# The last batches of a quantised gated feed-forward block: residual add of one batch on ScalarE and GpSimd, and the order of rounding and limits in the last quantiser

### What does this kernel compute?

```python
scale = cond @ norm_w.T + 1.0
ms = jnp.mean(x * x, axis=-1, keepdims=True)
h = x * (scale[:, None, :] * jax.lax.rsqrt(ms + EPS))
u = h @ up_w.T
val, gate = jnp.split(u, 2, axis=-1)
h = val * jax.nn.gelu(gate, approximate=False)
hq = h + jax.lax.stop_gradient(act_quant(h) - h)      # round to 8 bits, scale of the row's largest value
wq = down_w + jax.lax.stop_gradient(weight_quant(down_w) - down_w)   # -1, 0, 1 times one scale
y = hq @ wq.T
return y + x

def act_quant(x):
    scale = 127.0 / jnp.clip(jnp.max(jnp.abs(x), axis=-1, keepdims=True), 1e-05, None)
    return jnp.clip(jnp.round(x * scale), -128.0, 127.0) / scale
```

### What was edited?

Rows of `BEFORE` leave their bank by ScalarE (`y_scale`: times the row's scale, into the staging tile), and GpSimd adds `x` in place. VectorE has no output of `BEFORE` left in the end part. In the quantiser of `LAST` the rounding comes first and leaves f16 values, and the limits follow, in f16, on VectorE for all pairs. Pairs 1, 3 and 5 are rounded on ScalarE (before: 1, 3, 5, 7); VectorE limits a pair two steps after it was scaled. TensorE's row tiles 2 and 3 of `BEFORE` wait for ScalarE's `y_scale` of tiles 0 and 1.

```diff
-    STAGED_AT = {0: 0, 1: 1, 3: 2, 5: 3}
+    ROUNDED_ON_ACT = [1, 3, 5]
...
             for t in range(TT):
-                store_y(BEFORE, t)
+                sp.wait_ge(yb_done, t + 1)
+                sp.dma_start(out_v[BEFORE, :, t, :], ystage[:, t % 2, :]).then_inc(ystage_free[t % 2], 16)
                 if t + 2 < TT:
                     load_xres(BEFORE, t + 2)
             for t in range(TT):
-                sp.wait_ge(y_done, TT * LAST + t + 1)
+                sp.wait_ge(y_done, TT * BEFORE + t + 1)
...
+            for t in range(TT):
+                pool.wait_ge(yb_scaled, t + 1)
+                pool.wait_ge(xres_loaded[t % 2], 32 * BEFORE + 16 * (t // 2 + 1))
+                pool.tensor_tensor(ystage[:, t % 2, :], ystage[:, t % 2, :], xres[:, t % 2, :], ALU.add).then_inc(yb_done, 1)
...
-                act.wait_ge(qe_clipped, i + 1)
+                act.wait_ge(q_scaled, PAIRS * LAST + (i + 1))
                 act.activation(pair, pair, ACT.Copy, bias=MAGIC).then_inc(qe_magic, 1)
 
             def q_round(i):
-                act.wait_ge(qe_magic, (i + 1) // 2)
+                act.wait_ge(qe_magic, ROUNDED_ON_ACT.index(i) + 1)
                 act.activation(q_of(LAST, i), h_tiles(LAST, 2 * PAIR_ORDER[i], 2), ACT.Copy, bias=-MAGIC)\
-                    .then_inc(qe_ready_act, 1)
+                    .then_inc(qe_rounded_act, 1)
+            def y_scale(t):
+
+                act.wait_ge(dq_ready, BEFORE + 1)
+                act.wait_ge(y_psum, TT * BEFORE + (t + 1))
+                act.wait_ge(ystage_free[t % 2], 32 * BEFORE + 16 * (t // 2 + 1))
+                act.activation(ystage[:, t % 2, :], Y[t % 2][:, :], ACT.Copy, scale=dq[:, t:t + 1]).then_inc(yb_scaled, 1)
 
...
-            for i in range(1, PAIRS, 2):
+            y_scale(0)
+            y_scale(1)
+            for i in ROUNDED_ON_ACT:
                 add_magic(i)
                 q_round(i)
+                if i == ROUNDED_ON_ACT[0]:
+                    y_scale(2)
+                    y_scale(3)
...
+            def qe_round(i):
+                dve.wait_ge(q_scaled, PAIRS * LAST + (i + 1))
+                dve.tensor_scalar(q_of(LAST, i), h_tiles(LAST, 2 * PAIR_ORDER[i], 2), MAGIC, MAGIC, ALU.add, ALU.subtract)\
+                   .then_inc(qe_rounded, 1)
             def qe_clip(i):
-                pair = h_tiles(LAST, 2 * PAIR_ORDER[i], 2)
-                dve.wait_ge(q_scaled, PAIRS * LAST + (i + 1))
-                dve.tensor_scalar(pair, pair, QMAX, QMIN, ALU.min, ALU.max).then_inc(qe_clipped, 1)
-
-            def qe_round(i):
-                dve.wait_ge(qe_clipped, i + 1)
-                dve.tensor_scalar(q_of(LAST, i), h_tiles(LAST, 2 * PAIR_ORDER[i], 2), MAGIC, MAGIC, ALU.add, ALU.subtract)\
-                   .then_inc(qe_ready, 1)
+
+                if i in ROUNDED_ON_ACT:
+                    dve.wait_ge(qe_rounded_act, ROUNDED_ON_ACT.index(i) + 1)
+                else:
+                    dve.wait_ge(qe_rounded, i + 1 - sum(j < i for j in ROUNDED_ON_ACT))
+                dve.tensor_scalar(q_of(LAST, i), q_of(LAST, i), QMAX, QMIN, ALU.min, ALU.max).then_inc(qe_ready, 1)
 
...
-            for i in range(PAIRS + 1):
-                if i < PAIRS:
-                    q_scale(LAST, i)
-                if i in STAGED_AT:
-                    staged_out(BEFORE, STAGED_AT[i])
-                if i < PAIRS:
-                    qe_clip(i)
-                if i > 0 and i % 2:
-                    qe_round(i - 1)
+            for i in range(PAIRS):
+                q_scale(LAST, i)
+                if i not in ROUNDED_ON_ACT:
+                    qe_round(i)
+                if i >= 2:
+                    qe_clip(i - 2)
+            for i in range(PAIRS - 2, PAIRS):
+                qe_clip(i)
...
                     pe.wait_ge(q_ready, PAIRS * b + PAIRS)
-                    if t >= 2:
+                    if t >= 2 and isinstance(b, int) and b == BEFORE:
+                        pe.wait_ge(yb_scaled, t - 1)
+                    elif t >= 2:
                         pe.wait_ge(y_done, TT * b + (t - 1))
...
-                if i % 2:
-                    pe.wait_ge(qe_ready_act, i // 2 + 1)
-                else:
-                    pe.wait_ge(qe_ready, i // 2 + 1)
+                pe.wait_ge(qe_ready, i + 1)
```

More of the change, by code:

```diff
@@ L312, in gated_ffn_program @@
         q_ready = sem("q_ready")
-        qe_clipped = sem("qe_clipped")
         qe_magic = sem("qe_magic")
+        qe_rounded = sem("qe_rounded")
+        qe_rounded_act = sem("qe_rounded_act")
         qe_ready = sem("qe_ready")
-        qe_ready_act = sem("qe_ready_act")
         y_psum = sem("y_psum")
         y_done = sem("y_done")
+        yb_scaled = sem("yb_scaled")
+        yb_done = sem("yb_done")
         xres_loaded = [sem(f"xres_loaded{i}") for i in range(2)]
```

### What did one profiled run look like?

How to read it: one execution, slowest core, us unless ns; L and a number is a source line. 1 busy time by engine, 2 the same in 40 slices (tenths; PEclk the granted TensorE clock), 3 DMA queues, 4 the chain that set the end, 5 groups by cost and what they waited for, 6 DMA issues and landing times.

```text
span 820.6 us, 17515 instructions
## 1 busy us (share of the span) xinstructions
PE 770.3 (94%) x6385; PEld 636.2 (78%) x6385; DVE 616.1 (75%) x890; ACT 428.6 (52%) x997; POOL 250.9 (31%) x313
## 2 busy tenths in 40 slices
PE   5788887987999999999999999999999999999987
PEld 4677776875778897789878887789868987888853
DVE  5889798889854896389846895489657994589577
ACT  4677565564544664355543654355535654445523
POOL 4477777343421232112221232123211232111100
PEclk9999999999999999999999999999999999999999
DMA  4546662745455255443456154535545245505512
GB/s 142 208 133 205 192 213 119 295 156 166 177 184 184 65 197 182 136 173 134 149 179 228 53 194 142 187 114 179 170 163 179 94 175 185 186 32 195 187 52 77
DMA packets 34507, 130.88 MB, mean 159 GB/s; under 512 B 3224, under 2 KB 3744, under 8 KB 34464
## 3 DMA queue, kind: packets, MB, share of 16 engines
q1 hardware_dynamic: 34448, 130.30, 47.1%
q10 hardware_dynamic: 16, 0.00, 0.0%
HBM read 110.89 MB, written 19.40 MB: 159 GB/s over the span
## 4 chain that ended last, share of the span: by engine, by line
PE 73%; DVE 5%; DMA 2%; issue 1%; POOL 1%; ACT 1%; SPq 0%; DVEq 0%; POOLq 0%; ACTq 0%
PE A L1003 11%; PE A L1006 11%; PE A L1005 11%; PE Y L1055 11%; PE B L1006 8%; PE B L1003 8%; PE B L1005 8%; DMA xin<-in_x_dram 2%; DVE h L801 1%; PE X L971 1%; DMA dwb<-in_L_cond_down_w_dram 1%; PE X L1043 1%; DVE h L816 0%; DVE mpart L780 0%; DVE wst L848 0%
## 5 line engine op out<-in xcount | busy, mean ns | idle before, releaser
L1003 PE MATMUL A<-xT,wslots 128*128 (+1 forms) x1024 | 282.2, 276 | 14.8 <-ACT snapC L571 8.5
L1005 PE MATMUL A<-xT,wslots 128*128 (+1 forms) x1024 | 282.2, 276 | 0.0
L1006 PE MATMUL A<-xT,wslots 128*128 (+1 forms) x1024 | 282.1, 275 | 0.0
L475 POOL TENSOR_TENSOR snapC<-snapC 128x256 f32<-128x256 f32 x128 | 101.1, 790 | 463.5 <-ACT snapC L571 462.9
L1005 PE MATMUL B<-xT,wslots 128*128 (+1 forms) x768 | 210.2, 274 | 0.0
L1003 PE MATMUL B<-xT,wslots 128*128 (+1 forms) x768 | 210.2, 274 | 0.0
L1006 PE MATMUL B<-xT,wslots 128*128 (+1 forms) x768 | 210.2, 274 | 0.0
L767 DVE SCALAR_TENSOR_TENSOR h<-h,c_all,g 128x512 f32<-128x512 f32 (+1 forms) x128 | 108.3, 846 | 118.7 <-ACT g L594 117.9
L1003 PEld LDWEIGHTS A<-xT,wslots 128*128 128x128 f16 x1024 | 101.2, 99 | 30.9 <-ACT snapC L571 9.8
L1005 PEld LDWEIGHTS A<-xT,wslots 128*128 128x128 f16 x1024 | 101.2, 99 | 15.1
L1006 PEld LDWEIGHTS A<-xT,wslots 128*128 128x128 f16 x1024 | 101.3, 99 | 12.7
(11 more groups left out here) (128 smaller groups left out, 920.1 us busy)
## 6 DMA issues: line engine op xcount, KB each, us to landing
wslots<-w_scratch SPq DMA_DIRECT2D x84, 896.0 KB, 4.7
w_scratch<-wslots SPq DMA_DIRECT2D x12, 896.0 KB, 4.6
wst<-in_L_cond_up_w_dram SPq DMA_DIRECT2D x16, 512.0 KB, 6.2
xin<-in_x_dram SPq DMA_DIRECT2D x8, 1024.0 KB, 7.3
dwb<-in_L_cond_down_w_dram SPq DMA_DIRECT2D x16, 512.0 KB, 4.5
wst<-in_x_dram SPq DMA_DIRECT2D x28, 256.0 KB, 5.4
out_dram<-wst SPq DMA_DIRECT2D x28, 256.0 KB, 5.2
xin<-in_x_dram SPq DMA_DIRECT2D x4, 256.0 KB, 5.1
```

Of the source, the lines that this page charges most:

```text
L475: pool.tensor_tensor(snapC[:, s % 2, 0:H], snapC[:, s % 2, 0:H], snapC[:, s % 2, H:T], ALU.add)\
L1003: pe.matmul(into, high, xh, start=(start and kp == 0), stop=False, skip_group_check=not start)
L1005: pe.matmul(into, high, xl, start=False, stop=False, skip_group_check=not start)
L1006: mm = pe.matmul(into, low, xh, start=False, stop=last, skip_group_check=not start)
```

### How long did it take before?

| what | value |
|---|---|
| time, median of 3 runs (range) | 823.17 us (820.63 to 823.93) |
| profiled execution: its time / its span | 822.39 us / 820.6 us |
| busy over the span: TensorE, VectorE, ScalarE, GpSimd | 94%, 75%, 52%, 31% |
| from 794.4 to 801.3 us: busy TensorE, VectorE, ScalarE, GpSimd | 6.86, 6.87, 2.11, 0.00 us |
| from 801.3 to 811.8 us: the same | 10.50, 10.40, 4.70, 0.00 us |
| VectorE's first `q_scale` of `LAST` starts | 792.41 us |
| VectorE's last rounding (L820) ends | 811.90 us |
| the limits in f32 on VectorE (L816), mean of 8 | 688 ns |
| ScalarE's second step of the last pair (L604) ends | 813.48 us |
| last matmul ends / last store issued by | 817.23 us / 818.45 us |

### What happened to the run time?

Run time stayed within half a per cent, down by 0.45%.

| | before | after |
|---|---|---|
| median of 9 runs (range) | 823.02 us (820.63 to 824.24) | 819.86 us (816.38 to 820.61) |
| profiled execution: time / span | 822.39 / 820.6 us | 818.25 / 816.4 us |
| scale transposes of `LAST` start | 791.77 us | 791.26 us |
| from there to the end of the span | 28.83 us | 25.14 us |

The ratio after to before is 0.9955, 95% interval 0.9938 to 0.9973: 0.45% faster, or 3.7 us (the two medians differ by 3.16 us, which the interval covers). The single times of one kernel spread by up to 4.2 us, in good part because of what lies ahead of the end part: in the traces of this study the scale transposes (L1049 before, L1070 after) start anywhere from 791.3 to 795.9 us. So the experiments are judged by the last row of the table, the stretch from these transposes to the end of the span. It is 3.69 us shorter (28.83 less 25.14).

A forecast was written before the change was run, and what follows sets the result against it. TensorE was taken to bound the kernel where the change acts, but for two gaps: 2.07 + 1.75 = 3.8 us off 823.17 gives 819.3 us, range 817.2 to 821.6.

The forecast's parts named there:

- two idle times of TensorE: End part: 2.07 us before row tile 2 of the last but one batch and 1.75 us before the last two pairs, both to go.
- that GpSimd's adds would hardly touch VectorE: VectorE's chain in the end part: steps beside GpSimd stretch far less than whole adds, as in the main loop (738 against 688 ns).
- 0.7 us to spare at pair 5: Second gap, before the last pairs: pair 5 ready near 807.2 us, TensorE wants it at 807.9.
- Pair 5 was forecast ready 15.43 us: VectorE's quantiser of the last batch: pair 5 ready near 807.2 us on the old trace's clock.
- The 4.1 us that the forecast named: Rival: three adds of 1.6 us each stop VectorE fully, pair 5 4.1 us late; with slower limits 824 us; slower: chance 0.05.
- the main loop's mean of 0.50 us: VectorE's chain for the last batch: eight limits of 0.50 us each.
- overlap of 0.07 us: VectorE's chain for the last batch: some 0.07 us overlap for each step, taken off the summed step times.
- an estimate of 1.58: GpSimd's adds for the last but one batch: twice 790 ns each; with their stores they end near 806 us, off the path.
- ScalarE's bank copies: Last but one batch: a scaled copy takes 680 ns, so tile 0's bank is free near 789 us, tile 1's near 792.7.
- VectorE's chain from its first scaling to its last limit: Last batch's quantiser: eight scalings, five roundings and eight limits, less overlaps, near 15.8 us.
- the forecast time of 808.2 us: End of VectorE's chain for the last batch, which reached 811.9 us before; pairs 6 and 7 ready by then, wanted at 809.7.
- The tail behind the last matmul: End of the program, behind the last matmul: it stays, with no gain counted.

### Why was the prediction right, and where it missed?

Forecast was 819.3 us, 3.8 us less than before, from two idle times of TensorE that would vanish (2.07 us until VectorE had emptied a bank, 1.75 us until ScalarE had rounded the last pairs). Measured were 819.86 us and a ratio of 0.9955 (0.9938 to 0.9973). The stretch from the last scale transposes to the end of the span went from 28.83 to 25.14 us.

**The main cause is what was forecast: TensorE bounds the end of the program, and it no longer waits in the two places.** By the starts of its matmuls, the two waits cost 2.23 and 1.92 us before; after, one new wait cost 0.46 us. That is 3.69 us less, the whole difference of the stretch. Putting the first wait back alone shows it too: with row tile 2 of the last but one batch held until VectorE's first rounding had ended and nothing else changed, TensorE stood idle for 2.38 us there and the stretch was 27.26 us, 2.12 of the 3.69 us lost. With only the new order of rounding and limits, and the banks still emptied by VectorE, the first wait stayed (2.07 us), the second was gone, and the stretch was 26.93 us.

**That the sum came so close is in part luck.** It added the idle times as the timeline's brackets give them, 3.82 us, where the starts of the matmuls show 4.15 us lost, and it put the new wait of 0.46 us at nothing. The two errors nearly offset each other. With the adds cut to 4 of 512 columns, which takes the new wait away, the stretch was 4.10 us shorter than before and not 3.8.

**The step that missed: that GpSimd's adds would hardly touch VectorE.** The forecast had named the danger and dismissed it because roundings in the main loop took 738 ns on average against 688 for like steps elsewhere, and it trusted 0.7 us to spare at pair 5, the sixth of the eight pairs of hidden tiles. In the changed kernel one rounding took 0.94 instead of 0.69 us and one f16 limit 1.14 instead of 0.42, 0.97 us together. Pair 5 was forecast ready 15.43 us after the start of the scale transposes. It came at 16.39 (first of three limits, 807.23 + 0.42 less 791.26), and TensorE lost 0.46 us there. With the adds cut it came at 15.42 us (808.77 + 0.42 less 793.77), the wait went, and the stretch was 24.73 us. So the delay at pair 5 is the adds' doing. The 4.1 us that the forecast named for the case that every add stops VectorE for its whole length did not come either: of the three adds in VectorE's chain two held a step, for 0.25 and 0.72 us.

The forecast's 15.43 us hides two errors that offset each other. Its limits, at the main loop's mean of 0.50 us, took 0.42 where no add was running, and its overlap of 0.07 us from step to step was about 0.05 (with the adds cut, 15.66 us of steps up to pair 5 took 14.78 us, over 18 seams).

The trace of before already held the warning, which the mean had hidden. Its rows for the loop's rounding (L806) and its f16 limit (L811) give the count, then shortest, median and longest in ns:

```profile
L806 DVE TENSOR_SCALAR q<-h x56: 693/694/1493, 164.5 to 756.0; 128x1024 f16<-128x1024 f32 x51, 128x1024 f16 x5
```

```profile
L811 DVE TENSOR_SCALAR q<-q x56: 426/427/1139, 165.2 to 756.7; 128x1024 f16<-128x1024 f16 x56
```

The median step is not held at all, and the longest is held by 0.8 and 0.7 us. These are GpSimd's holds: the rounding of 1493 ns started at 207.53 us, 0.09 us into a GpSimd step of 1.04 us, and ended at 209.03, 0.55 us after that step. A mean of 738 says how often a step meets GpSimd, not what it costs when it does.

**The two parts are not worth their sum of waits, and the forecast did not ask.** With only the bank outputs moved to ScalarE and GpSimd, and the order of limits and rounding as before, no gain showed: two comparisons gave 0.9985 (0.9963 to 1.0006) and 1.0002 (0.9986 to 1.0018), and the stretch was 30.07 and 30.03 us. TensorE started row tile 2 early and ran into a VectorE that GpSimd had slowed (three steps of 0.69 us took 0.94, 1.04 and 1.76), so it waited three times, 3.68 us in all by its starts against 4.15 before. Its last matmuls then ran partly at the lower clock and took 1.69 us longer. With the adds cut to 4 columns in that same kernel one wait of 1.85 us was left, the stretch was 26.70 us and the ratio 0.9959 (0.9942 to 0.9976). So the early bank is worth 1.79 us (26.93 less 25.14) behind the new quantiser, and without it no gain was seen: VectorE's shorter chain is what pays for GpSimd's adds.

Smaller terms: the adds took 1.27 us each once VectorE had started its quantiser, 1.68 for the first, against an estimate of 1.58; ScalarE's bank copies 683 ns against 680; VectorE's chain from its first scaling to its last limit 16.42 us (791.90 to 808.32) against 15.8, and 15.45 with the adds cut. That it ended near the forecast time of 808.2 us is owed to its start, which lay 0.51 us earlier than in the trace of before. The tail behind the last matmul was the same within 0.1 us.

### What carries over to other kernels?

When work moves from VectorE to GpSimd, count what GpSimd's instructions take from VectorE's steps that start beside them, by the longest and the median of such a step in the trace and not by its mean. Where an engine is fed by another with little to spare, removing its first wait can just move the wait, as it did here until the feeder's chain was made shorter too. For a gain of half a per cent, compare a stretch between two fixed events in the traces: the parts ahead of it moved the single times by 4 us.

### What did the runs show of the hardware?

VectorE's rounding and limit steps did not slow down in proportion beside a GpSimd add. Each that started during an add of 512 columns finished soon after the add's end: 0.55 us (794.10 against 793.55) and, in the kernel that only moved the bank outputs, 0.55 us (803.90 against 803.35) for the steps of 0.69 us, and 0.27 us (799.60 against 799.33) for the step of 0.42. That is little less than their own length, so they had hardly begun before. In the main loop of the kernel before it is the same: the nine roundings that took over 0.75 us all ended 0.55 us after a GpSimd step, and the nine limits that took over 0.8 us 0.28 to 0.29 us after one. GpSimd's power step over 4 columns (L448) did not hold them: five roundings of 0.69 us ran inside such steps, one from 280.70 to 281.39 us inside 280.09 to 281.43. The scalings of 1.21 us, with one input in PSUM, kept their length beside the adds of 512 columns.

The Trainium skill, SBUF — State Buffer, section "Who interferes with whom", says that of a VectorE step in a two-port mode and a GpSimd instruction whichever comes first gets the shared pair of ports for its whole length, and the other waits. By that rule the trace agrees: the limit of 0.42 us that started 0.40 us into an add took 1.14 us and ended only after the add. The roundings that ran unheld inside GpSimd steps over 4 columns do not fit a hold for the whole length, and there the measurement decides. Which mode VectorE's steps ran in no trace shows.

TensorE's granted clock fell for a part of the time to the lower of its two levels (1.2 GHz) under the last matmuls in both profiles of the kernel that only moved the bank outputs (0.59 from 817.3 to 820.4 us in one, 0.68 from 814.0 to 816.5 us in the other), after idle times of 0.69 and 2.35 us. After one idle time of 2.38 us (row tile 2 held back) or 1.85 us (bank outputs moved, adds cut) the last matmuls kept their 1.89 us for eight, and so they did in the kernel before, after idle times of 2.07 and 1.75 us (granted clock 1.00 from 813.6 to 817.3 us). What exactly tips it was not tried.
